# Three attention stages of a fused four-layer kernel take over the norms and router products around them

## The diff under test

Both attentions now make their input norm, their output norm and the router's logits inside their pipeline, and the three norm stages with a router behind them and the one ahead of the 16-head attention are gone. Per group, VectorE takes the statistics only; a GpSimd chain of eleven small operations (`scale_and_shift`) makes the scale and the shift; ScalarE scales the tiles with them; TensorE transposes, ScalarE copies to `xnT`, TensorE makes the logits (into unused columns of the projection's bank or of the output's bank) and VectorE copies them. In the 16-head attention the transposes of tokens take turns with those of the probabilities in their two banks, and VectorE does the residual ahead of the two clips, not between them. Both loops run some steps longer for the last groups.

```diff
+        def scale_and_shift(pool, chain, g, double, done):
+            r = slice(g * G, g * G + G)
+            stats, moments, mean, rstd = all_stats[:, r, :], all_moments[:, :, r], all_mean[:, r], all_rstd[:, r]
+            a, c = (1 + EPS, EPS * EPS) if double else (1.0, EPS)
+            pool.tensor_tensor(moments[:, 0, :], stats[:, :, 1], stats[:, :, 4], ALU.add)
+            pool.tensor_tensor(moments[:, 2, :], stats[:, :, 2], stats[:, :, 5], ALU.add)
+            chain.then(pool.tensor_tensor(moments[:, 1, :], stats[:, :, 1], stats[:, :, 4], ALU.subtract))
+            pool.tensor_scalar(mean, moments[:, 0, :], 0.5, None, ALU.mult)
+            chain.then(pool.tensor_tensor(moments[:, 3, :], moments[:, 1, :], moments[:, 1, :], ALU.mult))
+            chain.then(pool.tensor_scalar(moments[:, 3, :], moments[:, 3, :], P / 4, None, ALU.mult))
+            chain.then(pool.tensor_tensor(moments[:, 2, :], moments[:, 2, :], moments[:, 3, :], ALU.add))
+            chain.then(pool.tensor_scalar(moments[:, 2, :], moments[:, 2, :], a / P, c, ALU.mult, ALU.add))
+            chain.then(pool.tensor_tensor(rstd, moments[:, 2, :], minus_half[:], ALU.pow))
+            chain.then(pool.tensor_tensor(moments[:, 0, :], mean, rstd, ALU.mult))
+            pool.tensor_scalar(all_shift[:, r], moments[:, 0, :], -1.0, None, ALU.mult).then_inc(done.sem, 1)
...
         def attention64(n, prefetch=None, route=None, width=E, double=False, gamma=None, beta=None):
...
+            lg_bank = wo_bank[:, P:P + G * width]
-            LAST = B + 1
+            LAST = B + 6
...
+            def tail_group(m, k):
+                g, rest = divmod(m - 4 - k, G)
+                return [g] if rest == 0 and 0 <= g < NG else []
...
+                units += [("n", h, 0) for h in tail_group(m, 4)]
...
                     def project(m):
                         after(pe, oT_ok, m + 1)
                         after(pe, x_ok, m)
+                        after(pe, lg_ok, (m - 5) // 4)
...
+                    def router_product(g):
...
+                        pe.wait_ge(*out_ok(g + 1))
+                        after(pe, lg_ok, g)
+                        after(pe, x_ok, min(g * G + 2 * G, B))
+                        for j in range(G):
+                            ins = pe.matmul(lg_bank[:, j * width:(j + 1) * width], xnT[:, g * GT + j * P:g * GT + (j + 1) * P], route[:],
+                                            start=True, stop=True)
+                        ins.then_inc(lg_made.sem, 1)
...
+                        for h in tail_group(m, 5):
+                            router_product(h)
                         if 0 <= behind < B:
                             project(behind)
                         for h in head_group(m, 3):
                             unit("t", h, 0)
+                        for h in tail_group(m, 4):
+                            unit("n", h, 0)
...                                                      # ScalarE: normalise_in, tokens_out, normalise_out
+                        for j in range(G):
+                            b = g * G + j
+                            ins = act.activation(xn[:, j, :], x[:, b, :], ACT.Identity, scale=all_rstd[:, b:b + 1], bias=all_shift[:, b:b + 1])
+                        ins.then_inc(xn_ok.sem, 1)
...                                                      # VectorE: token_spread and normalise_in go
+                        for h in tail_group(m, 5):
+                            keep_logits(h)
+                        for h in tail_group(m, 1):
+                            out_moments(h)
...                                                      # GpSimd, at the end of step m
-                        for g in head_group(m, 2):
+                        for g in head_group(m, 1):
                             power(g)
+                        for g in tail_group(m, 2):
+                            out_power(g)
+                    out_power(NG - 1)
...
-        def attention16(prefetch=None):
+        def attention16(prefetch=None, route=None, width=E):
...
+            LAST = B + 7
+            lg_bank = oz_bank[:, 2 * P:2 * P + G * width]
...
+            turns = [("t", 0), ("t", 1)]
+            for m in range(-1, LAST):
+                if 0 <= m < B:
+                    turns += [("p", 4 * m + q) for q in range(4)]
+                turns += [("t", g) for g in head_group(m, 3)] + [("n", g) for g in tail_group(m, 3)]
...                                                      # VectorE
                     for m in range(-1, LAST):
                         ahead, behind, older = m + 1, m - 1, m - 3
+                        if 0 <= older < B:
+                            residual(older)
                         if ahead < B:
                             clip(ahead, 0)
-                        if 0 <= older:
-                            residual(older)
-                        if ahead < B:
                             clip(ahead, 1)
                         if 0 <= behind < B:
                             outputs(behind)
+                        for h in tail_group(m, 4):
+                            keep_logits(h)
+                        for h in head_group(m, 0):
+                            token_moments(h, moments_ok)
+                        for h in tail_group(m, 0):
+                            dve.wait_ge(*x_ok(h * G + G))
+                            token_moments(h, out_moments_ok)
...                                                      # GpSimd
                     for m in range(B):
                         shift(m, 0)
                         shift(m, 1)
+                        if m % G == 0:
+                            pool.wait_ge(*xn_ok(m // G + 1))
                         pool.tensor_tensor(x[:, m, :], x[:, m, :], w["bo"][:], ALU.add).then_inc(biased.sem, 1)
                         if m // G + 1 < NG:
                             mask(m // G + 1, m % G)
+                        for g in head_group(m, 1):
+                            scale(g)
+                        for g in tail_group(m, 1):
+                            out_scale(g)
...
-        attention64(0, prefetch=later_loads)
+        attention64(0, prefetch=later_loads, route=router[0], width=2 * E)
+        routing("product")
         later_weights()
-        norm_stage(route=router[0], width=2 * E)
-        routing("product")
         feed_forward(0, ...)
-        norm_stage()
-        attention16(prefetch=l2_loads)
-        norm_stage(route=router[1])
+        attention16(prefetch=l2_loads, route=router[1])
         routing("top6")
         feed_forward_scaled(1, ...)
-        attention64(2)
-        norm_stage(double=True, gamma=gamma2, beta=beta2, route=router[2])
+        attention64(2, route=router[2], double=True, gamma=gamma2, beta=beta2)
         routing("top2")
```

More of the change, by code:

```diff
@@ L549, in attention64 @@
             moments_ok = sig("moments_ready")
+            out_moments_ok = sig("out_moments_ready")
             biased, x_ok, chain_s = sig("x_biased"), sig("x_updated"), sig("attention_steps")
+            xn_out_ok, out_turned, out_ok, lg_made, lg_ok = (sig(k) for k in (
+                "xn_out_ready", "xn_out_turned", "xnT_out_ready", "logits_made", "logits_ready"))
+            out_rstd_ok = sig("out_rstd_ready")
             s_bank, t_bank, o_bank, wo_bank, unit_bank = psum[:, 0:2, :], banks[2:4], banks[4], banks[5], banks[6:8]
+            lg_bank = wo_bank[:, P:P + G * width]
             heads_of = s_bank[:, :, 0:4 * KEYS].rearrange("p i (h k) -> p i h k", h=4)
-            LAST = B + 1
+            LAST = B + 6
             def head_group(m, c):
@@ L642, in project @@
                         ins.then_inc(wo_made.sem, 1)
+                    def router_product(g):
+                        if n == 0 and g == 0:
+                            pe.wait_ge(*later(loads[later]))
+                        pe.wait_ge(*out_ok(g + 1))
[5 more added lines that the diff above has]
+                        ins.then_inc(lg_made.sem, 1)
                     unit("t", 0, 0)
@@ L693, in turned_probs, with normalise_in @@
                         act.copy(probsT[:, 4:8, :], t_bank[1][0:KEYS, :].rearrange("p (h s) -> p h s", h=4)).then_inc(pT_ok.sem, 1)
+                    def normalise_in(g):
+                        act.wait_ge(*rstd_ok(g + 1))
+                        after(act, turned, g)
+                        for j in range(G):
+                            b = g * G + j
+                            ins = act.activation(xn[:, j, :], x[:, b, :], ACT.Identity, scale=all_rstd[:, b:b + 1], bias=all_shift[:, b:b + 1])
+                        ins.then_inc(xn_ok.sem, 1)
                     def tokens_in(g):
@@ L697, in tokens_in, with normalise_out, tokens_out @@
                         act.copy(xnT[:, g * GT:(g + 1) * GT], bank_of(("t", g, 0))[:, :]).then_inc(xnT_ok.sem, 1)
-                    tokens_in(0)
-                    tokens_in(1)
+                    def normalise_out(g):
```

(162 more changed lines are left out.)

20 lines of the change are left out of this document (11 added, 9 removed).

## What the kernel has to compute

```python
def _layernorm(x, axis=-1, eps=1e-05):
    m = jnp.mean(x, axis=axis, keepdims=True)
    v = jnp.var(x, axis=axis, keepdims=True)
    return (x - m) / jnp.sqrt(v + eps)
...
# x: (32, 128, 128), ctx_768: (32, 120, 96)
x = x + jnp.tanh(g_xattn[0]) * _L0_xattn_ref(_layernorm(x), ctx_768, ...)   # 8 heads of 64
x = x + jnp.tanh(g_ffn[0])   * _L0_ffn_ref(_layernorm(x), ...)              # router and gating products, 8 experts
x = x + jnp.tanh(g_xattn[1]) * _L1_xattn_ref(_layernorm(x), ctx_768, ...)   # 16 heads of 8, clamped scores
x = x + jnp.tanh(g_ffn[1])   * _L1_ffn_ref(_layernorm(x), ...)              # router, top 6 of 8
x = x + jnp.tanh(g_xattn[2]) * _L2_xattn_ref(_layernorm(x), ctx_768, ...)   # 8 heads of 64
x = x + jnp.tanh(g_ffn[2])   * _L2_ffn_ref(_layernorm(x), ...)              # a second norm with gamma and beta, router, top 2
...
```

## Where the time went without the edit

| what | us |
|---|---|
| median of 3 runs | 2817.13 |
| the profiled execution's own time | 2814.68 |
| its span | 2813.0 |
| TensorE busy (share of the span) | 2425.7 (86%) |
| VectorE busy | 1681.3 (60%) |
| ScalarE busy | 1081.0 (38%) |
| GpSimd busy | 1081.6 (38%) |
| norm stage behind the first 8-head attention, granted TensorE clock 0.50 from 262 to 303 | 257.85 to 295.31 |
| norm stage ahead of the 16-head attention | 975.56 to 1003.0 |
| norm stage behind the 16-head attention | 1262.55 to 1298.97 |
| norm stage behind the second 8-head attention | 1671.53 to 1707.48 |
| 16-head attention, first product to last residual | 1003.64 to 1262.55 |

### One profiled run, no edit

The page is one execution under the profiler, slowest core; times in us unless marked ns, Lnnn a source line. Parts: engine busy times, 40 slices in busy tenths (PEclk is TensorE's granted clock), DMA queues, the critical chain, the costliest instruction groups (busy, mean ns, idle before and its releaser), DMA issues. The chain is left out here.

```text
span 2813.0 us, 43960 instructions
## 1 busy us (share of the span) xinstructions
PE 2425.7 (86%) x13859; PEld 1566.0 (56%) x13859; DVE 1681.3 (60%) x4441; ACT 1081.0 (38%) x2149; POOL 1081.6 (38%) x1464
## 2 busy tenths in 40 slices
PE   6997899999999878875989976999999999568865
PEld 3775566666666546554447755665555555245323
DVE  6886333333333467775258865477888878732665
ACT  3553222222222145551235542565555655310211
POOL 2333588830000056652433331455555645300331
PEclk9998899999999979995999996999999999655875
DMA  7000000000000030001200000000000000022001
GB/s 190 1 1 1 1 1 1 0 2 0 0 0 0 0 96 2 2 2 28 76 18 2 1 1 1 1 1 1 1 1 1 1 1 1 0 60 60 0 0 30
DMA packets 52015, 41.10 MB, mean 15 GB/s; under 512 B 11744, under 2 KB 42218, under 8 KB 51850
## 3 DMA queue, kind: packets, MB, share of 16 engines
q1 hardware_dynamic: 49698, 37.85, 4.9%
q10 hardware_dynamic: 2112, 1.13, 0.2%
q0 software_dynamic: 48, 0.13, 0.0%
HBM read 36.74 MB, written 2.36 MB: 14 GB/s over the span
## 5 line engine op out<-in xcount | busy, mean ns | idle before, releaser
L1309 DVE TENSOR_TENSOR big_b<-big_b,psum 128x512 f32<-128x512 f32 x256 | 176.0, 687 | 428.0 <-PE psum L1264 379.4
L1284 ACT ACTIVATE big_b<-psum 128x512 f32<-128x512 f32 x256 | 152.9, 597 | 513.9 <-PE psum L1262 513.9
L1253 PEld LDWEIGHTS psum<-big_a,big_b 128*128 128x128 f32 x2048 | 268.6, 192 | 121.5 <-issue 121.5
L1262 PE MATMUL psum<-xnT,big_a 128*128 (+1 forms) x512 | 263.8, 597 | 9.0 <-PEq L1115 9.0
L1253 PE MATMUL psum<-big_a,big_b 128*128 128x128 f32 x2048 | 269.5, 275 | 0.0
L1264 PE MATMUL psum<-xnT,big_a 128*128 (+1 forms) x512 | 262.3, 594 | 0.0
L1981 POOL TENSOR_TENSOR big_a<-big_a 128x512 f32<-128x512 f32 x100 | 128.5, 1285 | 308.0 <-DVE big_a L1961 237.5
L1711 PEld LDWEIGHTS psum<-big_b,big_a 128*128 128x128 f32 x1600 | 208.5, 196 | 66.7 <-issue 63.0
L803 POOL TENSOR_TENSOR big_b<-big_b 128x960 f32<-128x960 f32 x64 | 114.6, 1791 | 284.3 <-DVE big_b L738 284.3
L1711 PE MATMUL psum<-big_b,big_a 128*128 128x128 f32 x1600 | 218.8, 281 | 0.0
L469 POOL TENSOR_TENSOR all_rstd<-all_spread,minus_half 128x4 f32 x40 | 39.9, 1037 | 459.9 <-DVE all_spread L433 459.9
(11 more groups left out here) (359 smaller groups left out, 5057.1 us busy)
## 6 DMA issues: line engine op xcount, KB each, us to landing
big_b<-expert_weights SPq DMA_DIRECT2D x64, 128.0 KB, 3.0
big_a<-kernel_pad SPq DMA_DIRECT2D x8, 1024.0 KB, 9.8
x<-in_x_dram SPq DMA_DIRECT2D x4, 512.0 KB, 9.2
big_a<-in_L_ffn_w_gate_dram SPq DMA_DIRECT2D x1, 2048.0 KB, 8.5
big_a<-in_L_ffn_w_up_dram SPq DMA_DIRECT2D x1, 2048.0 KB, 13.5
out_dram<-x SPq DMA_DIRECT2D x8, 256.0 KB, 2.3
big_a<-in_L_ffn_down_w_dram SPq DMA_DIRECT2D x1, 1536.0 KB, 8.2
big_b<-in_ctx_dram SPq DMA_DIRECT2D x2, 720.0 KB, 12.3
```

What stands on the lines that cost most here:

```text
L1253: ins = pe.matmul(sum_bank[order.index(e) % SUMS][:, j * P:(j + 1) * P], hidden[c % HIDDEN][r, j * P:(j + 1) * P], parts[c][2][r, :], star ...
L1262: pe.matmul(gate_bank[c % 2][:, :], gate, tokens, start=True, stop=True).then_inc(g_made.sem, 1)
L1284: act.activation(acted[c % 2], gate_bank[c % 2][:, :], ACT.Silu).then_inc(silu_ok.sem, 1)
L1309: dve.tensor_tensor(hidden[c % HIDDEN], acted[c % 2], up_bank[c % 2][:, :], ALU.mult).then_inc(h_ok.sem, 1)
```

## On the chip

Faster: a run takes 2.9% less time than it did.

The kernel takes 2735.36 us (median of 4 runs, 2732.76 to 2739.52) against 2816.66 of the kernel before on the same chip: a ratio of 0.9713, 95% interval 0.9696 to 0.973, about 81 us less. The profiled execution took 2732.76 us, its span 2731.0.

A forecast was written before the change was run, and what follows sets the result against it. The 8-head loop was taken as bound by TensorE, with no engine full in the 16-head loop. 89 - 26 - 6 - 3 was put at about 55 us saved, giving 2762 us, range 2730 to 2790.

The forecast's parts named there:

- give-back: Time the attention loops return: 26 us in two 8-head loops, 6 in their openings, 3 in the 16-head loop.
- The main cause: Four norm stages, where nothing overlaps, shrink to one group's latency each: gross about 89 us gained.
- the sum: One group's latency left of an output norm, statistics through logits copy and hand-overs: about 11.5 us.
- 3 us lost: 16-head loop: two GpSimd chains a group ahead of the shifts, against the residual moved ahead of the clips.
- The price in the 8-head loops: Four transposes and four products added per group on full TensorE, about 1.6 us with bank wait: 13 us a stage.
- The opening: Start of each 8-head loop waits for two GpSimd chains instead of VectorE's: 3 us each, 6 together.
- The other end: Doubled GpSimd chains delay 16-head shifts and 8-head probabilities, 4 us in 24 groups twice over: about 2850 us; slower given 0.02.

## Afterwards

### Why the prediction was right in direction and too small

The forecast was 2762 us, range 2730 to 2790, from a gain of about 89 us in the norm stages and a give-back of 35 (the terms as written add to 54 us, not 55). Measured: 2735.4, with 87.7 gained in the places of the norm stages and 5.6 given back in all the rest.

**The main cause held.** The kernel got faster because four norm stages, in which the engines worked over all 32 tiles with no attention work beside them, became one group's latency each, the rest running under the attention loops. With all of the change but the residual's new place the kernel took 2748.0 us, 70.1 less than the kernel before on the same chip. The three output norms with their routers fell from 36 to 37.5 us to 12.3 to 13, the input norm of the 16-head attention with the opening behind it from 35.2 to 17.7: 87.7 us by the traces, 89 forecast. With the 8-head attentions alone changed the kernel took 2786.7 us, 31.5 less, as those two stages give in the trace of the whole change. The forecast had said that in a norm stage nothing overlaps; in the first one GpSimd's eight powers (270.39 to 278.40) ran beside scalings and transposes, but nothing of the attention did. Inside the tail the sum erred in parts that cancelled, so that it came this close is partly luck: eleven GpSimd operations took 3.57 us, not 4.5; the four scalings 1.65, not 1.2; and 2.0 us pass ahead of the statistics, since VectorE copies the logits of the group before first. The Trainium skill's page "ScalarE: Activation LUTs", under "Rules for kernel authors", budgets about 0.3 us an activation with a pointer operand and 0.83 ns an element; by an estimate from these figures 128 elements take some 0.4 us. The trace agrees, with 0.41 each (1.65 for four in a row).

**The step that failed is the give-back.** In the 16-head loop the prediction counted 3 us lost: two GpSimd chains a group ahead of the shifts, against a residual that moved ahead of the clips. The loop gained 12.3 us. The 16.6 us that the forecast read as TensorE's wait for the residual are the wait of its weight loads over 160 us; the matmuls themselves waited 11.7 us there and 16.4 over the whole loop. The two parts were measured apart:

- The residual's place is worth 11 to 13 us. With it put back into its old place in the changed kernel the time rose by 12.7 us (11.2 against the kernel before on each chip) and the loop from 239.4 to 251.9; moved alone in the kernel before, it took 13 us off the whole and 12.1 off the loop. TensorE's wait for it was 16.4 us before and is zero; with the residual moved alone, 4.7 of these came back as other waits.
- The GpSimd chains cost about 4 us, not the 15 to 20 that a loss of 3 beside that gain implies. With ten of the eleven operations left out of every chain inside the loop, 35 us of GpSimd's busy time, the loop was 3.9 us shorter and the kernel 3.5. The engine had 89 us of waiting ahead of its shifts in the kernel before, 35 in the changed one: the chains went into the gaps.
- The added products cost the loop next to nothing. With the residual in its old place the loop with all norm work takes 251.9 us and the loop without it 251.8. TensorE got 14.5 us of new products, but scores and products with the values took less time for the same counts, and the idle time ahead of the scores fell by 5. In the old loop a group begins with a wait of some 2.6 us for the masked keys, and with the residual moved alone it was 3.0; in the changed kernel it was 1.5 to 2.3. The granted clock fell to 0.50 seven times, once a group, in the three loops without the norm work, wherever the residual stood, and once or twice in the three loops with it; over the loop it is 0.92 before and 0.96 after. So the clock goes with the norm work. Which part of that work keeps it up (the transposes in the gap, the shorter wait for the keys or the products) was not tried apart.

**The price in the 8-head loops was too high.** The loop is bound by TensorE, as forecast: busy for all of 180 us in the stretch where it was 178 before. But 16 us a stage were charged, 1.6 for each of eight groups and 3 for the opening. From the first residual to the last the loop is 7.8 us longer (204.5 against 196.7); where it runs steadily, four tiles take 28.17 us against 27.03, so 1.1 a group. At full clock the four products hold TensorE for 0.81 us and the four transposes for 0.53, by the start of the next group of matmuls behind them, 1.34 together; the ring of banks adds no wait that shows. That the other 0.2 a group came out of waits of the old loop fits its 178 busy us of 180. The opening costs nothing: the first query product comes 2 us later, but the first residual comes 37.1 us after the first statistics, and 37.7 before. In the old opening VectorE joined the third group's statistics between two tiles, and one operation of 128x4 took 1.68 us while GpSimd was at a longer one (the kernel before, second 8-head attention):

```profile
1467.28 1.79 POOL L803 TENSOR_TENSOR big_b<-big_b 128x960 f32<-128x960 f32 x1 [3.24 <-DVE big_b L738]
```

```profile
1467.41 1.68 DVE L426 TENSOR_SCALAR all_mean<-all_moments 128x4 f32<-128x4 f32 x1
```

Beside an idle GpSimd the same operation took 0.17. That work is off VectorE now. The Trainium skill's page "SBUF — State Buffer", under "Who interferes with whom", says that VectorE and GpSimd share a pair of ports, which the first holds for its whole instruction while the other is blocked, when VectorE runs in a mode that uses both ports. The trace agrees, the short operation ending with the long one (1469.09 and 1469.07); its mode shows in no row. That the move off VectorE alone gave back the 2 us of the opening was not tried.

**Not foreseen:** 3.8 us more behind the last router, where nothing was changed. The last layer's attention ran there at a granted clock of 0.77 against 0.81, and took 147.6 us against 143.9; over the six kernels, all with the same code in it, it took between 143.9 and 150.7. With the residual moved alone, and no new norm in the kernel, it took 146.6.

**The other end.** The forecast put slow GpSimd chains at about 2850 us, by 4 us in each of 24 groups twice over; that is 192 us, which would give some 2950. A chain took 3.57 us where 4.5 was reckoned, so this did not arise.

### What to carry to other kernels

Where a stage takes its engines one after another, fold it into the loop beside it, and price the rest as one group's latency; here that gave 89 us where 87.7 were measured. Price the added work by the waits of the engine that gets it, not by its busy share: 35 us on an engine that had 89 us of waits cost about 4, while 1.3 us a group on a full engine cost 1.1. And look for a small operation between two long ones of an in-order engine that frees another engine's buffer: moving one residual of 0.28 us was worth 12 us.

### What the runs showed of the hardware

TensorE's idle time was paid twice in the 16-head loop: as a wait, and by a granted clock of 0.50 behind it. A wait of 3.02 us ahead of a group's scores was followed by scores of 1.98 us, and one of 1.49 us by scores of 1.09. The slow stretch does not always fall on the scores: behind another wait of 3.03 us they took 1.09, and the products after them ran at the lower clock. With the residual in its old place in both, the scores took 40.4 us over the loop without the norm work and 37.5 with it, and the mean granted clock was 0.92 and 0.97.

A chain of dependent GpSimd operations of 128x4 costs about 0.29 us a link (in the tail behind the first 8-head attention three in a row start at 268.80, 269.10 and 269.39), the power 1.04.
